# One more head in four slots summed by VectorE instead of TensorE

**Trace summary.** One profiled execution on the slowest core, in us unless ns is written; L12 is line 12 of the kernel. 1 busy time (PEld: TensorE's weight loads), 2 busy tenths in 40 slices (PEclk: granted clock), 3 DMA queues, 4 the chain that ended last, 5 costly groups with the idle time before them and its releaser, 6 DMA issues. The chain is left out here.

```text
span 2377.7 us, 42605 instructions
## 1 busy us (share of the span) xinstructions
PE 2068.4 (87%) x9958; PEld 1307.7 (55%) x9958; DVE 1708.7 (72%) x4042; ACT 1620.8 (68%) x5200; POOL 1259.7 (53%) x2131
## 2 busy tenths in 40 slices
PE   4899999999999999999976829499969999599996
PEld 2455555555555555555554623365636767366775
DVE  5999999899899898999964232588756665366663
ACT  3888888788888788888852313699636776166772
POOL 2567677576676666776763131288744332244330
PEclk9999999999999999999996968599979999699997
DMA  1000000000000000000003110022110000000000
GB/s 42 1 1 3 11 8 4 3 18 4 3 16 4 5 7 12 4 1 18 1 1 119 52 48 16 14 98 98 62 40 1 1 1 1 31 1 1 1 1 18
DMA packets 32114, 45.96 MB, mean 19 GB/s; under 512 B 7242, under 2 KB 23636, under 8 KB 31572
## 3 DMA queue, kind: packets, MB, share of 16 engines
q1 hardware_dynamic: 30820, 40.86, 5.5%
q0 software_dynamic: 1024, 2.10, 0.3%
HBM read 37.70 MB, written 5.24 MB: 18 GB/s over the span
## 5 line engine op out<-in xcount | busy, mean ns | idle before, releaser
L405 ACT ACTIVATE a_prob<-a_scores,a_negmax 128x256 f32<-128x256 f32 x1536 | 707.5, 480 | 121.7 <-DVE a_negmax L506 91.5
L506 DVE TENSOR_REDUCE a_negmax<-a_scores 128x2 f32<-128x512 f32 x768 | 525.4, 684 | 57.3 <-PE a_scores L628 48.7
L628 PE MATMUL a_scores<-a_km,a_qT 32*128 32x512 f32 x1536 | 437.4, 647 | 65.0 <-ACT a_prob L405 57.9
L639 PE MATMUL a_heads<-a_prob,a_diag 128*128 128x256 f32 x1536 | 391.9, 389 | 11.8 <-POOL a_diag L308 8.4
L308 POOL TENSOR_TENSOR a_diag<-ident,a_rowinv 128x256 f32<-128x256 f32 x384 | 241.6, 634 | 160.2 <-DVE a_rowinv L547 153.2
L405 ACT ACTIVATION_READ_ACCUMULATOR a_prob<-a_scores,a_negmax 128x1 f32 x1536 | 323.3, 211 | 0.0
L639 PEld LDWEIGHTS a_heads<-a_prob,a_diag 128*128 128x128 f32 x1536 | 280.8, 193 | 63.5 <-POOL a_diag L308 25.6
L628 PEld LDWEIGHTS a_scores<-a_km,a_qT 32*128 32x128 f32 x1536 | 117.6, 185 | 198.6 <-issue 99.7
L1363 DVE TENSOR_TENSOR_SCAN c_state<-c_decay,c_psD 128x1024 f32<-128x1024 f32 x64 | 146.1, 2286 | 34.4 <-PE c_psD L1466 23.1
L1227 POOL TENSOR_TENSOR c_du<-c_state,c_c_row 128x1024 f32<-128x1024 f32 x64 | 151.4, 2367 | 33.7 <-DVE c_state L1363 24.6
L486 DVE SCALAR_TENSOR_TENSOR a_sums<-a_prob,a_rowinv,a_sums 128x256 f32<-128x256 f32 x288 | 141.0, 490 | 29.0 <-DVE a_rowinv L547 1.9
(11 more groups left out here) (286 smaller groups left out, 4349.7 us busy)
## 6 DMA issues: line engine op xcount, KB each, us to landing
c_c_row<-c_rows SPq DMA_DIRECT2D x32, 512.0 KB, 3.7
a_w<-in_a_w SPq DMA_DIRECT2D x12, 256.0 KB, 2.6
b_w<-in_b_w SPq DMA_DIRECT2D x1, 2816.0 KB, 14.2
a_rows<-in_a_rows SPq DMA_DIRECT2D x12, 128.0 KB, 2.0
b_w<-in_b_w SPq DMA_DIRECT2D x1, 1536.0 KB, 13.2
d_wqkv<-in_d_wqkv SPq DMA_DIRECT2D x2, 768.0 KB
b_rows_in<-b_zero SPq DMA_DIRECT2D x1, 1472.0 KB, 7.5
b_packed<-b_rows_in SPq DMA_DIRECT2D x5, 256.0 KB, 4.0
```

The lines of the kernel that those rows point to most:

```text
L405: ins = a.activation(prob[part % RING][:, c, :], psS[part % 2][:, c, :], ACT.Exp, bias=negmax[part % 2][:, c:c + 1], accum_out=rowsum[part ...
L506: v.tensor_reduce(negmax[part % 2][:, hs], psS[part % 2][:, hs, :], AX.X, ALU.max, negate=True).then_inc(s["negmax_ready"], 1)
L628: p.matmul(psS[part % 2][:, h * BH:(h + 1) * BH, :], qT[u][rows, t * P:(t + 1) * P], km[u][rows, c:c + BH, :], start=True, stop=True)\
L639: ins = p.matmul(psH[:, t, :], diag[part % RING][:, h, :], prob[part % RING][:, h * BH + 1, :], start=(j == 0 and h == 0), stop=(j == HG - ...
```

**Timings so far.**

- time, median of 3 runs: 2389.91 us (2384.93 to 2393.26)
- the profiled execution: 2379.46 us, span 2377.7 us
- TensorE matmul busy: 2068.4 us (87%)
- VectorE busy: 1708.7 us (72%)
- ScalarE busy: 1620.8 us (68%)
- GpSimd busy: 1259.7 us (53%)

**Computes.**

```python
q = (h @ wq.T + bq_).reshape(bh, sl, H, DH)
k = (h @ wk.T + bk_).reshape(bh, sl, H, DH)
scores = jnp.einsum('blhd,bmhd->bhlm', q, k) * inv_sqrt_d
w_avg = jax.nn.softmax(scores, axis=-1).mean(axis=1)
new_w = jax.nn.softmax(CSCALE * w_avg + rel[None], axis=-1)
sa = jnp.einsum('blm,bme->ble', new_w, h)
...
```

**Change tried.** In the second of the four slots of each row tile (slot number modulo 4 is 1) head 1 is also added by VectorE, after the slot's two maxima and ahead of the join; GpSimd makes one diagonal there instead of two, and TensorE adds head 3 alone. The other three slots stay as they are.

```diff
+THREE = (1,)
...
+                if k % HG in THREE:
+                    place(at + k + 2, "sum_c", l, q, k)
...
-                        g.tensor_tensor(diag[part % RING][:], ident[:].unsqueeze(1).broadcast_to([P, BH, P]),
-                                        rowinv[part % RING][:, 1::BH].unsqueeze(2).broadcast_to([P, BH, P]),
+                        c = BH if part % HG in THREE else 0
+                        own = rowinv[part % RING][:, c + 1::BH]
+                        n = CH // BH - c // BH
+                        g.tensor_tensor(diag[part % RING][:, 0:n, :], ident[:].unsqueeze(1).broadcast_to([P, n, P]),
+                                        own.unsqueeze(2).broadcast_to([P, n, P]),
                                         ALU.mult).then_inc(s["diag_ready"], 1)
...
                     v.scalar_tensor_tensor(dst[:, t, :], prob[part % RING][:, BH, :],
-                                           rowinv[part % RING][:, BH:BH + 1], psA[:, t, :],
+                                           rowinv[part % RING][:, BH:BH + 1], psA[:, t, :], ALU.mult, ALU.add)\
+                        .then_inc(s["part_done" if part % HG in THREE else "sum_done"], 1)
+
+                def sum_c(m, u, part):
+
+                    n = m * G8 + part
+                    t = part // HG
+                    v.wait_ge(s["part_done"], (m * TPS + t) * len(THREE) + THREE.index(part % HG) + 1)
+                    v.scalar_tensor_tensor(psA[:, t, :], prob[part % RING][:, 1, :],
+                                           rowinv[part % RING][:, 1:2], psA[:, t, :],
                                            ALU.mult, ALU.add).then_inc(s["sum_done"], 1)
...
-                run(v, do, first=("invert", "sum_a", "max0", "sum_b", "max1", "join"))
+                run(v, do, first=("invert", "sum_a", "max0", "sum_b", "max1", "sum_c", "join"))
...
-                        for h in range(HALVES):
-                            ins = p.matmul(psH[:, t, :], diag[part % RING][:, h, :], prob[part % RING][:, h * BH + 1, :],
-                                           start=(j == 0 and h == 0), stop=(j == HG - 1 and h == HALVES - 1))
+                        heads = (CH - 1,) if j in THREE else (1, CH - 1)
+                        for h, c in enumerate(heads):
+                            ins = p.matmul(psH[:, t, :], diag[part % RING][:, h, :], prob[part % RING][:, c, :],
+                                           start=(j == 0 and h == 0), stop=(j == HG - 1 and c == CH - 1))
                         ins.then_inc(s["head_done"], 1)
```

More of the change, by code:

```diff
@@ L210, in stage_a @@
                  "qk_ready", "km_ready", "scores_ready", "negmax_ready", "exp_done", "recip_done", "acc_step",
-                 "sum_done", "diag_ready", "head_done", "join_done", "mix_ready", "mixinv_done",
+                 "sum_done", "part_done", "diag_ready", "head_done", "join_done", "mix_ready", "mixinv_done",
                  "t_full", "t_free0", "t_free1", "r_ready", "rows2_ready", "gain2", "h2_ready", "y_ready", "stats0", "stats1", "stats2", "step0", "step1",
@@ L551, in do @@
                         sum_b(m, u, part)
+                    elif kind == "sum_c":
+                        sum_c(m, u, part)
                     elif kind == "join":
```

**Predicted.** The prediction took TensorE and VectorE to bound the attention stage in turns. The fuller engine's 5.8 us less per 200 us meant some 33 us over the stage; a third, 11 us, was taken as gain: 2378 us, range 2348 to 2408.

**After the run.** Change in run time: +0.65%.

The change made the kernel slower: 2404.93 us (2403.92 to 2406.38) against 2389.91 us (2384.93 to 2393.26), a ratio of 1.0065 with a 95% interval of 1.0047 to 1.0083. The profiled execution took 2406.38 us, its span 2404.6 us. Run again beside other kernels, the same change gave 1.0109 (1.0074 to 1.0144).

The account below looks back on a forecast made before the run.

Parts of the forecast that it names:

- TensorE bounds the stage in turns with VectorE, and a third of what the fuller engine is spared is gained: Attention stage: both engines close to full, neither alone sets the period; a third of 33 us gives an 11 us gain.
- 96 matmuls worth 49 us on TensorE: Attention row tiles: one 256-column matmul of the head sums removed from each of 96, at 0.51 us apiece.
- VectorE's wait for scores in slot 5: Removing the matmul ahead of scores that VectorE waits for was to help; that wait was 0.33 us in one slot.
- The score matmuls wait for the exponentials, and these for VectorE's maxima: Attention stage: score matmuls wait 73.7 us in all for exponentials, which wait for VectorE's maxima.
- The prediction's sum: Per 200 us of the attention stage: TensorE falls to 180.5 us, VectorE rises to 182.9; the fuller carries 5.8 less.
- 0.39 us for each added operation, 37 us in all, part of it on the path: VectorE's multiply-add in 96 row tiles, in slots closing with a join: 37 us, or 46 if nothing overlaps.
- The prediction's other side: VectorE later in most slots, removed matmul hidden, half of 37 us on the path: 2409 us; slower by over 0.3%: 0.28.
- GpSimd's halved diagonal is off the path: Attention row tiles: GpSimd's halved diagonal was claimed to lie off the path; no size was given.

**Why the prediction was wrong.**

The forecast was a gain of 11 us, stated as 2378 us (2389.91 less 11 is 2379); the kernel lost 15 us (2404.93 against 2389.91). That this still lies between the 2348 and 2408 us of the forecast is owed to a wide range and not to the mechanism.

**Main cause.** Of each sequence's eight slots, counted 0 to 7 by the heads that VectorE sums, slots 5 to 7 are where VectorE also has the MLP's sum, two sets of statistics and two norm operations. The second row tile's added operation stands in slot 5, ahead of the MLP's sum and its statistics. By nearly its price of 0.39 us it delays two things. One is GpSimd's chain of 6.2 us from those statistics to the second of VectorE's norm operations: it starts 17.84 us into the sequence instead of 17.46, and the next sequence begins 7.1 us after that start, with the change and without. The other is VectorE's own list up to the norm, 23.59 us instead of 23.21. So a steady sequence took 24.91 us instead of 24.55. With the change made in that row tile alone it took 24.94 us; in the other row tile alone, 24.51. With 0.39 us of VectorE's work taken out of the next slot, the norm was as early as before and the chain still late: 24.95. With the added operation put behind the statistics, the chain was as early as before and the norm still late: 25.02, in part because the norm then ran beside a diagonal that GpSimd makes. With both, the sequence took 24.55 us again and the kernel 2383.20 us against 2382.80. The loss is 0.37 us in a sequence of the middle four layers and 0.27 in the first and the last layer, some 16 us over all 48; in the profiles the stage grew by 17.3 us from the third sequence on.

**TensorE bounds the stage in turns with VectorE, and a third of what the fuller engine is spared is gained.** This is the step that failed first: the gain was forecast from 96 matmuls worth 49 us on TensorE less 37 us on VectorE. TensorE's busy share (94%) was taken for a bound. With the matmuls taken out and nothing added to VectorE, the sequence took 24.52 us and the kernel was not faster (ratio 1.0018, 1.0000 to 1.0035). The 0.43 us that the head sums of slots 0 and 1 lost came back as a longer wait for the exponentials, 0.40 to 0.82 us. VectorE's wait for scores in slot 5, 0.33 us, which the prediction hoped to shorten, was 0.32 with the lighter TensorE alone. That VectorE waited for scores was read rightly. That wait fell from 28.8 to 13.4 us in 800 us with the change, but with VectorE's work added and TensorE's left as it was it fell too, to 15.9: the added operation went into the wait, more than the scores came earlier.

**The score matmuls wait for the exponentials, and these for VectorE's maxima.** In the part of the sequence that ends with slot 5's end ScalarE runs on almost without a break, waiting 1.2 us in 16.2; it has the MLP's activations, the second softmax and a norm besides the exponentials. There the exponentials wait for ScalarE's earlier work. In six kernels the last of them started 17.35 to 17.38 us into the sequence, whatever VectorE and TensorE had been given or spared. The prediction's sum had only TensorE and VectorE in it, and ScalarE's share over 200 us (164.06, 82%) hid that it was full in one part of each sequence. The Trainium skill's page "Perfetto Trace Analysis" (section Optimization Strategy) says that kernels can have regimes in which the most contended engine changes; the trace agrees, within one sequence of 24.55 us.

**0.39 us for each added operation, 37 us in all, part of it on the path.** The price was right: the operation after it starts 0.39 us later. Half of them, those of the first row tile, cost a steady sequence nothing; the other half cost nearly their full price, 0.37 us. The prediction's other side, half of the 37 us on the path and 2409 us, is close to what came, but by luck: its reason was a VectorE that is later in most slots, and half of the added operations were free.

**GpSimd's halved diagonal is off the path.** The diagonals of these two slots are: left whole or halved, the sequence took 24.94 and 24.91 us. GpSimd is not. In slot 7 the second of VectorE's norm operations began 0.04 us after the end of GpSimd's chain, before the change and after it, and the chain begins on VectorE's statistics. GpSimd's busy share of 53% said nothing of that.

**What stays open.** The losses of whole kernels spread further than the steady sequences: 15.0 and 21.6 us for the change itself, 29.3 us with only the second row tile changed, and 4.7 us with only the first, where the steady sequence lost nothing. In the profiles what lies beyond the steady sequences was in the first two sequences (46.9 to 59.0 us in ten profiles) and in dips of TensorE's clock; whether the change makes these more frequent was not tried. How late VectorE's list alone could be before it costs time was not measured apart from GpSimd's diagonal beside it. That ScalarE sets the first part is read from the traces and from four kernels that could not move it; it was not tried by sparing ScalarE work.

**What to carry to other kernels.**

Busy shares over many repeats of a loop do not say which engine sets its length: cut one repeat into parts, and ask in each part which engine runs without a break, and which short operation that others start from stands behind the work to be added. Two ways that end together hide each other; a remedy for one of them can show nothing, so take both away before a theory is dropped. Work moved to an engine was cheapest here where that engine already waited for others. Putting it behind what another engine waits for paid only once the engine's own list was short enough too: 24.55 us against 25.02.

**What the runs showed of the hardware.**

**TensorE's granted clock fell in some executions and not in others.** In the stretch from 60 to 70 us the granted clock was 1.00 before and 0.50 after, 2.4 and 1.2 GHz (columns as in the stretches above; before first):

```profile
60.00:70.00 10.00, 8.77 (x38) 4.53 (x34) 9.34 (x21) 8.61 (x37) 4.14 (x5) 1.00 0.01 2
```

```profile
60.00:70.00 10.00, 10.00 (x22) 4.71 (x20) 5.26 (x11) 3.88 (x15) 1.96 (x4) 0.50 0.00 0
```

With it the stage's first two sequences took 55.2 us instead of 48.1. In the second profile of the same changed kernel the clock was 1.00 there and they took 47.2 us, so the change does not bring it on by itself. Nor is it the only reason for slow first sequences: with only the first row tile changed they took 52.9 us at a clock shown as 1.00, and four records of head sums from 50.76 us on took 2.08 us, against 1.13 before the change. Later dips cost time as well. In the profile after the change TensorE was busy 3.00 of the 4 us from 720 us on, at a clock of 0.74; from 724 to 728 us the clock stood at 0.50, and slot 1 of that sequence took 5.69 us instead of 2.99. The longest sequence with such a dip, in the second profile of the change, took 29.99 us instead of 24.90.

**VectorE's norm operations took longer beside GpSimd.** One of them, two records, took 0.59 us by itself, but 1.02 us where it ran while GpSimd made a diagonal from 795.73 us on, with the added operation put behind the statistics. Before the change and with it the same diagonal lay beside the second norm operation, which took 0.76 and 0.89 us. From the start of the first norm operation to the next sequence it was 1.34 us before the change and 1.46 with the operation behind the statistics, and the first began 0.35 us later in the sequence: together the 0.47 us that this kernel's sequence lost. The Trainium skill's page "SBUF — State Buffer" (section Who interferes with whom) says that VectorE's tensor_scalar, which these operations are, can enter modes that take a port pair shared with GpSimd, and that the engine which comes second is blocked until the first is done. The longer time beside a GpSimd operation agrees.
